# The last tile of gathered rows in a fused attention and product-key kernel: summed by VectorE instead of TensorE

## What was changed

VectorE sums the four quarters of the last gathered tile: `add_rows` reduces 16 scaled rows to `part` and adds it to `res`, which starts from `h1`. TensorE is left with two quarters (both of the tile before), laid between chunks of `weights`, and then runs `products` and `sums` without a break. ScalarE's gelus and row scalings of the quarters are put between single copies and single gelus of the dense tile, and VectorE's order of dot products, factors, one-hots and weighings is changed to fit. The dense work itself is the same.

```diff
@@ scalar engine, tail
-            for n, (t, j, q) in enumerate(LAST):
-                if n > 0:
-                    gelu(t, q)
-                if n < 2:
-                    copy_weights(i, range(n * CHUNKS // 2, (n + 1) * CHUNKS // 2))
-                elif n < 4:
-                    gelu_dense(i, range((n - 2) * SLICES // 2, (n - 1) * SLICES // 2))
-                if n > 0:
-                    scale_up(t, q)
+            def gelu_last(n):
+                gelu(LAST[n][0], LAST[n][2])
+
+            def scale_last(n, first=0, last=CH):
+                scale_up(LAST[n][0], LAST[n][2], first, last)
+
+            for c in range(CHUNKS):
+                copy_weights(i, [c])
+                if c == 3:
+                    gelu_last(1)
+                if 4 <= c < 12:
+                    scale_last(1, 2 * (c - 4), 2 * (c - 3))
+            for c in range(SLICES):
+                gelu_dense(i, [c])
+                if c == 3:
+                    gelu_last(2)
+                if 8 <= c < 8 + CH:
+                    scale_last(2, c - 8, c - 7)
+                if c == 19:
+                    gelu_last(3)
+            scale_last(3, 0, CH // 2)
+            gelu_last(4)
+            scale_last(3, CH // 2)
+            scale_last(4, 0, CH // 2)
+            gelu_last(5)
+            scale_last(4, CH // 2)
+            scale_last(5)
@@ vector engine, tail
-            for n, (t, j, q) in enumerate(LAST):
-                if n > 0:
-                    dots(t, j, q)
-                else:
-                    result_dense(i - 1)
-                if n == 2:
-                    result(t - 1)
-                if n < 2:
-                    one_hots(i, range(n * CHUNKS // 2, (n + 1) * CHUNKS // 2))
-                elif n < 4:
-                    weigh(i, range((n - 2) * SLICES // 2, (n - 1) * SLICES // 2))
-                if n > 0:
-                    factors(t, j, q)
+            def add_rows(t, j, q):
+                dve.wait_ge(s_scaled, t * (NK // 4) + (q + 1) * CH // 4)
+                link(nc.vector.tensor_reduce(part[:], rows[:, q * CH:(q + 1) * CH, D:2 * D].rearrange("p k d -> p d k"),
+                                             AX_X, ALU.add))
+                if q == 0:
+                    dve.wait_ge(s_out[j], stored(t))
+                last = nc.vector.tensor_tensor(res[:, j, :], h1[:, j, :] if q == 0 else res[:, j, :], part[:], ALU.add)
+                if q == QUARTERS - 1:
+                    last.then_inc(s_res, 1)
+                else:
+                    link(last)
+
+            result_dense(i - 1)
+            one_hots(i, range(0, 4))
+            dots(*LAST[1])
+            one_hots(i, range(4, 6))
+            factors(*LAST[1])
+            one_hots(i, range(6, CHUNKS))
+            dots(*LAST[2])
+            result(tile(i - 1, 0))
+            weigh(i, range(0, 4))
+            factors(*LAST[2])
+            weigh(i, range(4, 12))
+            dots(*LAST[3])
+            weigh(i, range(12, 24))
+            factors(*LAST[3])
+            weigh(i, range(24, SLICES))
+            dots(*LAST[4])
+            add_rows(*LAST[2])
+            factors(*LAST[4])
+            dots(*LAST[5])
+            add_rows(*LAST[3])
+            factors(*LAST[5])
+            add_rows(*LAST[4])
+            add_rows(*LAST[5])
             result_dense(i)
-            result(tile(i - 1, 1))
@@ tensor engine, tail
-            for n in range(len(LAST)):
-                if n < 2:
-                    weights(i, range(n * CHUNKS // 2, (n + 1) * CHUNKS // 2))
-                elif n < 4:
-                    products(i, range((n - 2) * SLICES // 2, (n - 1) * SLICES // 2))
-                else:
-                    sums(i, range((n - 4) * SLICES // 2, (n - 3) * SLICES // 2))
-                sum_up(*LAST[n])
+            weights(i, range(4))
+            sum_up(*LAST[0])
+            weights(i, range(4, 14))
+            sum_up(*LAST[1])
+            weights(i, range(14, CHUNKS))
+            products(i, range(SLICES))
+            sums(i, range(SLICES))
```

More of the change, by code:

```diff
@@ L147, in program @@
         res = sb("res", [P, GATHERED, D])
+        part = sb("part", [P, D])
         h1d = sb("h1d", [P, D])
```

## The computation

```python
h = tok(x); h = concatenate([h, txt], axis=1)            # 16 images x (16 patches + 128 texts) x 128
h = h + attention(layernorm(h))                          # 8 heads, causal, second-order Taylor kernel
# the feed-forward part, for every token (q_tok is its normalized row):
s, idx   = top_k(einsum('nhcf,hcef->nhce', qh, keys), 8) # 8 heads, two halves, 128 experts each
best_s, best_pos = top_k(all pairs of the 8 x 8, 8)      # 64 rows of the two tables per token
w_down, w_up = w_down_embed[indices], w_up_embed[indices]
x    = gelu(einsum('nd,nhkd->nhk', q_tok, w_down))
vals = x * softmax(best_s)
h    = h + einsum('nhk,nhkd->nd', vals, w_up)
```

## Where the time went without the edit

| what | value |
|---|---|
| median of three runs | 1145.27 us (1143.77 to 1146.83) |
| the profiled execution's own time | 1144.26 us |
| its span | 1142.5 us |
| TensorE busy | 955.8 us, 84% |
| VectorE busy | 878.6 us, 77% |
| ScalarE busy | 556.9 us, 49% |
| GpSimd busy | 780.7 us, 68% |
| one dot product of 128 numbers, VectorE (L648) | 284 ns and 79 ns to read the sum out |
| one scaled row, ScalarE (L468) | 391 ns |
| one dense gelu, 512 columns, ScalarE (L487) | 597 ns |
| one weighing, 512 columns, VectorE (L754) | 691 ns |
| granted TensorE clock, 1057 to 1072 us / 1072 to 1081 us | 1.00 / 0.81 |

### Its profile

One profiled execution on the slowest core, in us unless ns is written; L12 is line 12 of the kernel. 1 busy time (PEld: TensorE's weight loads), 2 busy tenths in 40 slices (PEclk: granted clock), 3 DMA queues, 4 the chain that ended last, 5 costly groups with the idle time before them and its releaser, 6 DMA issues.

```text
span 1142.5 us, 21024 instructions
## 1 busy us (share of the span) xinstructions
PE 955.8 (84%) x6460; PEld 736.2 (64%) x6460; DVE 878.6 (77%) x4721; ACT 556.9 (49%) x1434; POOL 780.7 (68%) x787
## 2 busy tenths in 40 slices
PE   8886757798977799977799977799987889987899
PEld 5343435587765578774668774568774668774777
DVE  2794868789888789878879887969887969778650
ACT  2113434457355557264547364557364546536570
POOL 1277777777777777776777776777776777777500
PEclk9898768599979699979789989889987789999999
DMA  2033343578744478744378754378763378774764
GB/s 95 22 106 108 102 151 107 157 242 279 251 138 128 129 248 282 247 139 142 103 236 280 240 187 139 105 238 278 243 231 88 106 230 286 230 247 123 250 201 152
DMA packets 98691, 207.48 MB, mean 182 GB/s; under 512 B 19473, under 2 KB 24338, under 8 KB 98578
## 3 DMA queue, kind: packets, MB, share of 16 engines
q0 software_dynamic: 36864, 100.71, 30.0%
q1 hardware_dynamic: 61138, 105.15, 27.4%
q10 hardware_dynamic: 576, 0.26, 0.1%
HBM read 204.87 MB, written 1.18 MB: 180 GB/s over the span
## 4 chain that ended last, share of the span: by engine, by line
PE 51%; DVE 32%; issue 6%; ACT 6%; POOL 4%; DMA 0%; DVEq 0%; ACTq 0%
PE X L1028 15%; PE ACC L981 11%; PE X L1017 7%; PE A L1002 6%; DVE stage L743 6%; DVE top_i L677 5%; DVE stage L742 4%; POOL rows L424 4%; DVE gd L754 4%; DVE top L674 3%; PE B L1090 3%; PE A L1109 3%; DVE rows L648 2%; ACT gd L477 2%; ACT rows L468 2%
## 5 line engine op out<-in xcount | busy, mean ns | idle before, releaser
L424 POOL DMA_INDIRECT rows<-in_table,idx x768 | 775.5, 1010 | 292.3 <-issue 230.9
L468 ACT ACTIVATE rows<-rows,vals 128x128 f32<-128x128 f32 x768 | 230.9, 391 | 9.5 <-DVE vals L656 9.5
L1002 PE MATMUL A<-stage 64*128 64x128 f32 x1536 | 145.0, 347 | 99.6 <-issue 63.7
L1017 PE MATMUL X<-q2Td,stage 128*128 128x128 f32 x1536 | 194.8, 284 | 20.9 <-ACT stage L487 20.9
L1017 PEld LDWEIGHTS X<-q2Td,stage 128*128 128x128 f32 x1536 | 186.5, 196 | 33.3 <-issue 30.2
L1002 PEld LDWEIGHTS A<-stage 64*128 64x128 f32 x1536 | 126.8, 245 | 119.9 <-issue 77.4
L981 PE MATMUL ACC<-rows,ident 128*128 128x512 f32 x384 | 193.0, 644 | 8.0 <-ACT rows L468 8.0
L648 DVE CUSTOM_DVE_ANT_0 rows<-rows,qin 128x128 f32<-128x128 f32 x768 | 167.0, 284 | 24.3 <-DMA rows<-in_table,idx 24.3
L477 ACT COPY gd<-A 128x512 f32<-128x512 f32 x192 | 102.8, 589 | 158.1 <-PE A L1002 155.1
L1028 PEld LDWEIGHTS X<-stage,gd 128*128 128x128 f32 x1536 | 174.8, 192 | 5.3 <-issue 5.3
L1028 PE MATMUL X<-stage,gd 128*128 128x128 f32 x1536 | 176.8, 275 | 0.0
(11 more groups left out here) (145 smaller groups left out, 793.3 us busy)
## 6 DMA issues: line engine op xcount, KB each, us to landing
stage<-in_down_t SPq DMA_DIRECT2D x192, 256.0 KB, 4.3
stage<-in_up_t SPq DMA_DIRECT2D x192, 256.0 KB, 4.1
rows<-in_table,idx POOLq DMA_INDIRECT x768
h<-in_txt SPq DMA_DIRECT2D x16, 64.0 KB
gd<-in_patches SPq DMA_DIRECT2D x1, 768.0 KB
out<-res SPq DMA_DIRECT2D x10, 64.0 KB
gd<-in_wq_ffn SPq DMA_DIRECT2D x1, 512.0 KB, 6.3
gd<-in_keys SPq DMA_DIRECT2D x1, 512.0 KB, 6.7
```

What stands on the lines that cost most here:

```text
L424: nc.gpsimd.indirect_dma_start(rows[:, k, :], None, table, bass.IndirectOffsetOnAxis(ap=idx[:, j, k:k + 1], axis=0)).then_inc(s_rows[c], 16)
L468: ins = nc.scalar.activation(up, up, ACT.Copy, scale=vals[:, k:k + 1])
L1002: last = mm(A[:, 2 * (s % 2) + h, n * P:(n + 1) * P], hot_i[r, buf, n, :], hot_w[r, buf, n, :], start=True, stop=True)
L1017: last = mm(X[:, s % 2, n * P:(n + 1) * P], w[:, n, :], q2Td[:], start=True, stop=True)
```

## Expected

The prediction took the tail as bound by TensorE in its order: 28.3 us of gaps removed, less 2 us allowed for DMA stalls, saves about 26 to 27 us, giving 1118.5 us, range 1113 to 1128 us.

## On the chip

Faster: a run takes 2.5% less time than it did.

| | before | after |
|---|---|---|
| median | 1144.52 us (1142.24 to 1146.83, 4 runs) | 1116.01 us (1113.84 to 1118.38, 4 runs) |
| span of the profiled execution | 1142.5 us | 1113.4 us |
| VectorE busy | 878.6 us, 77% | 892.9 us, 80% |
| TensorE busy | 955.8 us, 84% | 933.3 us, 84% |

The ratio is 0.9751, with a 95% interval of 0.9722 to 0.9781: the changed kernel is faster by 2.5%, or 28.5 us.

What follows compares the result with a forecast made beforehand.

Steps and rivals of the forecast that it cites:

- The gaps behind the blocks: TensorE's tail: gaps of 8.5, 8.4, 3.4 and 3.5 us go, but some 1.5 us of the second stays.
- The quarter ahead of the products: Last quarter before TensorE's products: 5.18 us plus about 1.5 us before it, moved between weights chunks, saves about 6 us.
- The low clock: TensorE's tail: the clock falls in waits for ScalarE's scaled rows, 0.81 against 1.00; counted within the gaps removed.
- The load on the DMA: Tail: without pauses, 49 us of stream and about 7 of gathers share some 60 us; 2 us of stalls allowed.
- The race beside the products: Products, 16 slices: ScalarE needs at most 0.6 + 0.39 us a slice against TensorE's 0.95, an even race.
- VectorE's hidden work: Beside 28.6 us of sums: 12 us of dot products, 11 us of reductions, ending about 4 us before the sums.
- The way to the other side: Tail: reductions over rows 1 KB apart about 10 us each, TensorE starved; about 1150 us; chance of slower 0.02.

## Review

### Why the prediction was right

The prediction was a sum of gaps taken out of TensorE's chain, 28.3 us, less 2 us for the DMA: 1118.5 us, in a range of 1113 to 1128. The kernel took 1116.01 us. The sum as written saves 26.3 us and, from 1145.27 us, gives 1119.0 us; the prediction went on with "about 26 to 27 us".

**The main cause.** TensorE's products and sums paced the tail, and the kernel before cut them in pieces, with quarters of gathered rows between. Four of these quarters are 14.0 us of work at the full clock and went to VectorE, where they were hidden; the waits for ScalarE's scaled rows took 8.0 us, and three quarters behind such waits took 5.6 us more than at the full clock, and both went too (what stayed is told below). From the first one-hot of the tail to the end the kernel before took 126.8 us and the changed one 100.6 us: 26.2 us less. It comes in three pieces that can be read from the two chains of waits:

| from, to | before | after | saved |
|---|---|---|---|
| first one-hot (1015.73, 1012.82) to first product | 41.35 | 36.00 | 5.35 |
| first product (1057.08, 1048.82) to first sum | 47.22 | 33.15 | 14.07 |
| first sum (1104.30, 1081.97) to the end | 38.2 | 31.4 | 6.8 |

That the tail alone was forecast at 26.3 us and came out at 26.2 us is in part luck: 0.4 us more than foretold stayed between products and sums, the quarter ahead of the products gave less than foretold, and the stream cost 1.1 us less, and these misses cancel. The other 2.9 us by which the profiled spans differ lie ahead of the tail, where the two kernels' code is the same. The spans of single executions differ by 3.0 us in the kernel before (7 runs) and by 4.5 us in the changed one (4 runs), and the measured ratio itself allows 25 to 32 us. So nothing here shows the 2.9 us to be an effect of the change.

**Two causes of nearly the same size.** Here the fine order is the changed kernel's, in which VectorE's and ScalarE's work on the quarters is laid between small pieces of the dense tile and the quarter ahead of the products lies between chunks of weights; the coarse order is that of the six blocks. With the fine order kept and the four quarters of the last tile given back to TensorE the kernel took 1130.47 us, 14.5 us over the changed one; its trace shows them as four pieces of 3.44 to 3.66 us and a last reduction of 0.69 us, and no wait between. With the sums on VectorE but the coarse order kept it took 1128.77 us, 12.8 us over. Against the kernel before (1144.3 us) the fine order alone saved 13.8 us and the moved sums alone 15.5 us. So about half of the gain is work off TensorE's chain, and about half is waits for ScalarE and the low clock behind them; no run parts the waits from the low clock, only the traces do. Neither alone gives what both give.

**The gaps behind the blocks** of products and sums were named as 8.5, 8.4, 3.4 and 3.5 us, to be gone but for 1.5 us of the second. That step held: 1.9 us stayed, between the last product and the first sum. The step was easy to trust because TensorE's blocks are so even: 15.16 us twice and 14.29 us twice in the kernel before, and 28.60 us for all sums in the changed one, which is twice 14.30.

**The quarter ahead of the products** was to move between chunks of weights, where TensorE has slack, and to save about 6 us: 5.2 us and a wait of 1.5 us before it. 5.35 us were saved, and both parts of the step were off. The wait before it was 2.3 us (TensorE's weights end at 1049.59 us, the quarter starts at 1051.90), so 7.5 us could have gone. But the quarter, 3.63 us at the full clock, found slack for only part of its length: it ran until 1046.84 us, VectorE's one-hots were done at 1045.61, and two chunks of weights (1.99 us) were still to come. From the last one-hot to the first product it took 8.7 us before and 3.2 us after; with no quarter there, one chunk of 1.16 us would be left, so by this estimate about 2 us of the quarter still show.

**The low clock** was counted inside the gaps and not on its own, and that was right to do. In the kernel before a quarter took 3.44 us behind running matmuls and 5.18 to 5.6 us behind a wait of 2.3 to 2.9 us. The granted clock was 1.00 in the one among the sums and 0.69 to 0.71, as a mean, in the three behind a wait; the one ahead of the products had 0.50, the lower level of 1.2 GHz, from 1051.9 to 1054 us and 1.00, the level of 2.4 GHz, from 1055 us on. From 1050 us on the changed kernel was granted 1.00 all through. This agrees with the Trainium skill, page "TensorE: Matmul & The Clock Gate", section "What's actually happening", which has the array at one of two clocks, 1.2 or 2.4 GHz, by how busy it has been.

**The load on the DMA** was the reason for a 2 us allowance. The stream was put at 49 us of the engines' time and the rest of the gathers at about 7 (a figure that the rows of before do not give; they show 9.8 us from 1048 us on); they took 45.8 and 8.1 us. The load came as said: the engines' share was 1.01 and 1.03 during the products, where the kernel before had 0.86 in its first block. What it cost was less: all products took 31.2 us, 0.9 us over the two blocks of before, and the trace shows 0.6 us of waits for the stream. Why the eight buffers were enough was not tested; that the stream just kept up is what the trace shows. The race beside the products, 0.99 us of ScalarE's work a slice against TensorE's 0.95 in 16 slices, cost nothing: the trace has no wait of TensorE for ScalarE there.

**VectorE's hidden work** beside the sums was foretold nearly right in its sum and wrong in both terms. It was put at 12 us of dot products and 11 us of reductions, 23 us; from the first of these dot products to the last addition it took 24.2 us. The dot products take 0.213 us each from start to start, 6.8 us for 32, since reading the sum out overlaps the next one; the mean durations added up count that twice. The reductions took 3.72 us each, 14.9 us for four, as their elements cost 1.82 ns where the estimate took 1.35. The additions into `res`, the factors and a wait of 1.0 us for ScalarE's rows, about 2.5 us, stood in neither term. That the misses of 5.2 us, 3.9 us and 2.5 us nearly cancel is luck; VectorE waited 5.1 us for the last sum, where about 4 us were foretold. That this margin is real and small is shown by doing each reduction twice: 14.6 us more work on VectorE made the kernel 9.1 us slower.

**The way to the other side**, reductions several times slower over rows 1 KB apart and a starved TensorE, did not come; the reductions took 3.72 us each against the 2.8 us estimated, a third more, and TensorE waited 0.6 us for the stream.

### What to carry to other kernels

Where one engine paces a stage in even blocks, the gain of clearing its chain can be summed from the starts in the chain of waits: the gap between two blocks contains the work, the wait before it and the low clock after it, and only the first is the work's own cost. Move work to an engine with room, and split what feeds the pacing engine (here sixteen scalings ahead of one gelu) into small pieces; here the first was worth 14.5 us and the second, with the quarter moved between the weights, 12.8 us. Before counting moved work as hidden, compare its end with the end of what should hide it: here the one-hots ended first, and some 2 us showed. Then look at how much room the receiving engine has left: 5.1 us here, less than one more quarter of 16 dot products (3.4 us) and a reduction (3.7 us) would take.

### What the runs showed of the hardware

VectorE reduced 16 values that lie 1 KB apart in SBUF at 1.82 ns each (3,720 ns for 2,048), against 1.35 ns for four values from PSUM (690 ns for 512) and 1.0 ns for neighbouring values in SBUF (503 ns for 336 and 776 ns for 608, by their difference). Those two also give a part that does not grow with the elements, 503 less 336 ns, or 0.17 us. If it is the same in all (an estimate), the reduction from PSUM comes to 1.0 ns a value and the one over 1 KB to 1.74 ns: then a quarter of the 1.35 ns was this fixed part, and the rate over 1 KB is further from the others than 1.82 against 1.35 says. No run changed the spacing alone, so that it is the spacing is an inference. The Trainium skill, page "SBUF — State Buffer", section "Specifications (TRN2)", speaks of 16-byte lines, with a penalty for each access that crosses to a new one; the slower rate over scattered elements agrees in direction.

In the run with the sums on VectorE and the coarse order, a wait of 5.1 us in the products was followed by 0.133 us a matmul over the next 112, against 0.118 before it. The granted clock was 0.50, the level of 1.2 GHz, from 1077.3 to 1080 us, and 1.00 from 1081 us on: the wait cost about 1.7 us more than its own length.
